# One-hot cross queries for half 0, its end in the third pass, and another set of half 1's maxima in the first pass

**Profiler page.** One profiled execution on the slowest core, in us unless ns is written; L12 is line 12 of the kernel. 1 busy time (PEld: TensorE's weight loads), 2 busy tenths in 40 slices (PEclk: granted clock), 3 DMA queues, 4 the chain that ended last, 5 costly groups with the idle time before them and its releaser, 6 DMA issues.

```text
span 1028.8 us, 16211 instructions
## 1 busy us (share of the span) xinstructions
PE 907.6 (88%) x6278; PEld 229.7 (22%) x6289; DVE 624.1 (61%) x1057; ACT 836.2 (81%) x969; POOL 84.9 (8%) x102
## 2 busy tenths in 40 slices
PE   7858884799999999999999989999999999998613
PEld 3423341111111122221121211211211111222302
DVE  6633386122222400024999965999992899998497
ACT  4524740699999999999999989999999999997140
POOL 4612552000000000010000000000000000000100
PEclk8955995799999999999999999999999999999766
DMA  4630512001001000003110110110110110110000
GB/s 107 156 100 24 146 47 54 14 24 36 24 25 35 20 25 1 1 24 70 36 35 25 32 28 21 36 35 25 36 32 24 36 31 17 35 32 1 0 0 21
DMA packets 54171, 37.78 MB, mean 37 GB/s; under 512 B 10428, under 2 KB 52864, under 8 KB 54080
## 3 DMA queue, kind: packets, MB, share of 16 engines
q1 hardware_dynamic: 51384, 31.60, 12.3%
q0 software_dynamic: 1632, 4.92, 1.8%
q10 hardware_dynamic: 1072, 0.15, 0.1%
HBM read 28.71 MB, written 7.87 MB: 36 GB/s over the span
## 4 chain that ended last, share of the span: by engine, by line
ACT 51%; issue 20%; PE 17%; DVE 6%; SPq 3%; DMA 2%; POOL 1%; POOLq 0%; another core or an unknown queue 0%; DVEq 0%
ACT PR L827 47%; PE ps L1488 5%; PE ps L1680 2%; SPq L225 2%; ACT PR L825 2%; PE ps L1465 2%; PE ps L1468 1%; ACT PR L786 1%; PE ps L1363 1%; DVE col L1214 1%; PE ps L1372 1%; PE ps L1445 1%; PE ps L1760 1%; DMA self_k_parts<-kpart 1%; SPq L216 1%
## 5 line engine op out<-in xcount | busy, mean ns | idle before, releaser
L827 ACT ACTIVATE PR<-ps 128x1024 f32<-128x1024 f32 x758 | 696.9, 1256 | 30.1 <-PE ps L1680 30.0
L1488 PE MATMUL ps<-PR,VC 128*18 128x512 f32 x3032 | 401.7, 602 | 0.9 <-ACT PR L827 0.8
L1680 PE MATMUL ps<-QQ,KX 50*128 50x512 bf16 x1516 | 276.8, 387 | 31.4 <-issue 17.5
L1680 PEld LDWEIGHTS ps<-QQ,KX 50*128 50x128 bf16 x1516 | 69.2, 93 | 412.8 <-ACT PR L827 370.7
L1025 DVE CUSTOM_DVE_ANT_0 ps<-ps,cmask 128x512 f32<-128x512 f32 (+3 forms) x128 | 60.8, 513 | 93.4 <-PE ps L1445 93.3
L1027 DVE TENSOR_REDUCE mx<-ps 128x1 f32<-128x512 f32 x64 | 42.7, 687 | 70.5 <-PE ps L1445 70.4
L1488 PEld LDWEIGHTS ps<-PR,VC 128*18 128x18 f32 x3032 | 50.9, 96 | 116.7 <-issue 99.9
L1445 PE MATMUL ps<-KS,QQ 48*128 48x512 bf16 (+1 forms) x192 | 55.1, 376 | 11.1 <-DVE mhigh L1025 3.6
L628 POOL TENSOR_SCALAR veps<-moments 128x4 f32<-128x4 f32 x4 | 1.0, 252 | 765.7 <-DVE moments L870 765.7
L1143 DVE TENSOR_SCALAR C<-ps 128x512 int32<-128x512 f32 x56 | 38.5, 687 | 34.7 <-PE ps L1697 34.7
L825 ACT ACTIVATE PR<-ps 128x1024 f32<-128x1024 f32 (+3 forms) x64 | 49.9, 977 | 4.5 <-PE ps L1468 4.5
(11 more groups left out here) (184 smaller groups left out, 804.7 us busy)
## 6 DMA issues: line engine op xcount, KB each, us to landing
KX<-ctx_k_parts SPq DMA_DIRECT2D x128, 72.0 KB
KX<-ctx_k_parts SPq DMA_DIRECT2D x128, 48.0 KB
ctx_k_parts<-cpart POOLq DMA_DIRECT2D x24, 192.0 KB, 3.1
C<-in_ctx SPq DMA_DIRECT2D x12, 256.0 KB, 3.1
KX<-ctx_k_parts SPq DMA_DIRECT2D x128, 24.0 KB
QQ<-q_parts SPq DMA_DIRECT2D x36, 64.0 KB
q_parts<-part SPq DMA_DIRECT2D x4, 384.0 KB, 2.7
self_k_parts<-kpart SPq DMA_DIRECT2D x4, 192.0 KB, 3.3
```

The source lines that it names most:

```text
L827: act.activation(PR[:, at, :, :], ps[:, b:b + 2, :], ACT.Exp, bias=BIAS0, scale=NATURAL).then_inc(s["x_exp"], 1)
L1488: last = mm(ps[32 * c:32 * c + 18, bank, lo:HALF], window, rows[c // 2][:, c % 2, lo:HALF], start=start and e == 0, stop=bool(stop and e = ...
L1680: last = mm(ps[:, b + a, :], KX[head_rows(a), j % 3, 2 * e + k, at:at + P], QQ[head_rows(a), qb, 4 * hb + 2 * e + k, :], start=True, stop= ...
```

**Old kernel.**

| | before |
|---|---|
| median of 3 runs | 1029.59 us (1023.2 to 1030.54) |
| the profiled execution, its span | 1030.63 us, 1028.8 us |
| granted TensorE clock, share of full | 0.926 |
| busy: PE, ScalarE, VectorE, GpSimd | 88%, 81%, 61%, 8% |
| ScalarE exponential of the cross passes (L827) | 758 instructions, 696.9 us |
| PE matmul of 48 x 512 bf16 (L1445), mean | 376 ns |
| half 0's cross queries' store begins; first cross scores | 166.40 us; 186.37 us |
| GpSimd begins the last chunk's third part (L616); half 0's query squares (L634) | 161.88 us; 164.22 us |
| last exponential ends | 944.84 us |

**Computes.**

```python
x = x + self_attention(layernorm(x))        # 1024 rows of 128, causal, 16 heads of 8
x = x + cross_attention(layernorm(x), ctx)  # ctx: 6404 rows of 128, 16 heads of 8
x = x + ffn(layernorm(x))

def self_attention(x):
    Q = (x @ W_dq) @ W_uq
    c = x @ W_dkv
    K, V = c @ W_uk, c @ W_uv
    return softmax(causal(Q K^T / sqrt(8))) V @ W_o
def cross_attention(q_in, ctx):
    q, k, v = q_in @ Wq / sqrt(8), ctx @ Wk, ctx @ Wv
    return softmax(q k^T) v @ Wo
def ffn(x):   # act_qdq: one scale for the whole tensor, from max |x|
    x = act_qdq(x)
    up, gate = act_qdq(x @ qdq(w_up).T), act_qdq(x @ qdq(w_gate).T)
    gate = act_qdq(gate * fixed_qdq_u16(sigmoid(gate)))
    return act_qdq(gate * up) @ qdq(w_down).T
```

**Change tried.** Half 0's cross queries: pairs 0 to 3 are laid out on PE by one-hot matmuls of the query parts and copied by ScalarE, pairs 4 to 7 still go through DRAM and are waited for only ahead of the second cross pass. The bound's maximum over partitions is made by one small PE matmul and a VectorE reduction in place of GpSimd's all-reduce. GpSimd takes half 0's query parts ahead of the last chunk's third part. PRE goes from 4 to 3: one set of 16 blocks of half 1's maxima (32 matmuls and reductions) leaves the front, and the first pass has 100 events at 11/6 of a place apart in place of 67 at 8/3. FIRST_V of the third pass goes from 8 to 17, so 28 groups are on VectorE in place of 29. Half 0's back transposes, projection, residual and row normalisation are in the third pass. In the tail only half 1 is left; its square root is on ScalarE, and GpSimd calls its all-reduce once on other data beforehand.

```diff
-PRE, PRE_UNITS = 4, 32
-
-
-SLOTS, HALF_GAP = 77, 12
-REDUCED_AT, TURNED_AT, OUT_AT = {16: 0, 32: 1, 60: 2}, {18: 0, 34: 1, 62: 2}, {40: 0, 56: 1}
+PRE, PRE_UNITS = 3, 32
+
+
+SLOTS, HALF_GAP = 73, 20
+REDUCED_AT, TURNED_AT, OUT_AT = {16: 0, 32: 1}, {18: 0, 34: 1}, {40: 0, 56: 1}
 
 SPREAD_PAIRS = 4
-HALF_STEPS = dict(back0=56, back1=57, attn_t=59, project=61, norm_t=64, query=66, norms=69)
-
-
-LATE_STEPS = dict(back0=8, back1=11, attn_t=14, project=17, norm_t=24, query=27, norms=32)
+HALF_STEPS = dict(back0=56, back1=57, attn_t=59, project=61, norm_t=64, query=66, norms=69, flag=71)
+
+
+LATE_STEPS = dict(back0=8, back1=11, attn_t=14, project=17, norm_t=24, query=27, norms=32, flag=36)
 WEIGHTS_BEHIND = (188, 192, 196)
 UNITS = NP
 BLK = 32
...
+FIRST_V, QUARTERS, VECTOR_LAG = (20, 17, 8), (0, 4, 8, 11), 30
+
+LAST_STEPS = dict(back0=14, back1=17, attn_t=20, project=23)
 
 
...
-        LATER_AT = [3 + 8 * m // 3 for m in range(len(LATER))]
+        LATER_AT = [3 + 11 * m // 6 for m in range(len(LATER))]
 
         def later_behind(n):
...
             if k:
-                return 2 * h + (name in ("back1", "project"))
+                return 2 + (name in ("back1", "project")) if h else 7
             if h:
                 return 6
-            return 4 if name in ("back1", "project", "query") else 3
+            return 4 if name in ("back1", "project", "query", "flag") else 3
 
...
                 sp.wait_ge(s["xq_stored"], 16 * h + 16)
-                fill_queries(sp, 1, xq_spread[h], h)
-
-            for c in range(4, 7):
-                load_chunk(c)
+                fill_queries(sp, 1, xq_spread[h], h, slice(0 if h else SPREAD_PAIRS, NP))
+
             shift_rows(0)
             for c in range(7, 10):
...
             cross_queries(0)
-            shift_rows(2)
 
             def slow_queries(qb, first):
...
                 load_keys(j, kx_loaded[j % 3])
-                if j == 4:
-                    shift_rows(3)
-                if j == 12:
-                    shift_rows(4)
+                if j in (4, 9, 14):
+                    shift_rows((4, 9, 14).index(j) + 2)
                 if j == 22:
                     cross_queries(1)
                 if j == 2 * KT // TILES + 2:
...
                 pool.tensor_tensor(csq[:, b, 0:n], cpart[:, b, 0, 0:n], cpart[:, b, 0, 0:n], ALU.mult).then_inc(s["k_sq"], 1)
+
+            def chunk_stored(c):
+
+                b, n = c % 2, chunk_rows(c)
                 pool.wait_ge(s["k_mid"], c + 1)
                 pool.tensor_tensor(cpart[:, b, 2, 0:n], crem[:, 0:n], cpart[:, b, 1, 0:n], ALU.subtract).then_inc(s["k_lo"], 1)
...
                 pool.wait_ge(s["xq_mid"], h + 1)
                 pool.tensor_tensor(part[:, 2, halves[h]], rem[:, halves[h]], part[:, 1, halves[h]], ALU.subtract).then_inc(s["xq_lo"], 1)
-                pool.wait_ge(s["bound_col"], h + 1)
-                pool.partition_all_reduce(col[:, 2 + h:3 + h], col[:, h:h + 1], P, ABSMAX).then_inc(s["bound_all"], 1)
 
             for c in range(NCH):
-                chunk(c)
+                chunk_parts(c)
+                chunk_stored(c)
             root(1, 0)
-            chunk(NCH)
+            chunk_parts(NCH)
             cross_half(0)
+            chunk_stored(NCH)
             root(1, 1)
             cross_half(1)
-            for h in range(2):
-                root(2, h)
+            root(2, 0)
+            pool.partition_all_reduce(col[:, 23:24], eps[:], P, ABSMAX)
             for k in range(5):
                 pool.wait_ge(s["am_col"], k + 1)
                 pool.partition_all_reduce(col[:, 9:10], col[:, 8:9], P, ABSMAX).then_inc(s["am_all"], 1)
...
                     self_unit(unit_behind(d))
+            for p in range(SPREAD_PAIRS):
+                act.wait_ge(s["spread_queries"], SPREAD_PAIRS + p + 1)
...
-            for h in range(2):
-                attention_copied(1, h)
+                if n == THIRD + LAST_STEPS["attn_t"] + 1:
+                    attention_copied(1, 0)
+            act.activation(junk[:, 0:1], eps[:], ACT.Sqrt).then_inc(s["junk"], 1)
+            attention_copied(1, 1)
+            act.wait_ge(s["junk"], 3)
+            act.wait_ge(ln[2]["var"], 2)
+            act.activation(std[:, 4:8], moments[:, 4:8, 1:2].rearrange("p t o -> p (t o)"), ACT.Sqrt, bias=eps[:]).then_inc(ln[2]["std"], 1)
 
...
 
-                dve.wait_ge(s["bound_all"], h + 1)
-                step(dve.tensor_scalar(col[:, 16 + h:17 + h], col[:, 2 + h:3 + h], -1.0 if force_exact else (SAFE / NATURAL) ** 2, None, ALU.is_gt))
+                dve.wait_ge(s["bound_row"], h + 1)
+                step(dve.reduce_max(col[0:1, 2 + h:3 + h], ps[0:1, half_bank(0, h, "flag"), 0:P], AX.X))
+                step(dve.tensor_scalar(col[0:1, 16 + h:17 + h], col[0:1, 2 + h:3 + h], -1.0 if force_exact else (SAFE / NATURAL) ** 2, None, ALU.is_gt))
                 dve.tensor_copy(flag[:, h:h + 1], col[0:1, 16 + h:17 + h]).then_inc(s["flag_ready"], 1)
 
...
                     dve.scalar_tensor_tensor(Y[k], GB[k], C3, V[k], ALU.add, ALU.mult).then_inc(s["v_exp"], 1)
                 next_bits(3)
 
+            def rows_max(h):
+
+                step(dve.tensor_reduce(col[:, 20 + h:21 + h], XN[:, 4 * h:4 * h + 4, :], AX.XY, ALU.max, apply_absolute_value=True))
+
...
                     pass_out(left)
+                    if left == 3:
+                        for a in range(2):
+                            attention_rows(1, 0, a)
+                        residual(1, 0)
+                        norm_rows(2, 0)
+                        dve.wait_ge(ln[2]["norm"], 1)
+                        rows_max(0)
                     left += 1
             for a in range(left, 6):
                 pass_out(a)
-            for h in range(2):
-                for a in range(2):
-                    attention_rows(1, h, a)
-            for h in range(2):
-                residual(1, h)
-            for h in range(2):
-                norm_rows(2, h)
+            for a in range(2):
+                attention_rows(1, 1, a)
+            residual(1, 1)
+            norm_rows(2, 1)
...
 
             dve.wait_ge(ln[2]["norm"], 2)
-            dve.tensor_reduce(col[:, 8:9], XN[:], AX.XY, ALU.max, apply_absolute_value=True).then_inc(s["am_col"], 1)
+            rows_max(1)
+            dve.reduce_max(col[:, 8:9], col[:, 20:22], AX.X).then_inc(s["am_col"], 1)
             scale_of(10, 11)
...
                         pe.wait_ge(fin[0]["attn"], 3)
+                elif h == 0:
+                    pe.wait_ge(s["x_out"], 2)
+                    if a:
+                        pe.wait_ge(fin[1]["attn"], 1)
                 bank = half_bank(k, h, f"back{a}")
...
                     query_norms(h)
+                if at == steps["flag"]:
+                    pe.wait_ge(s["bound_col"], h + 1)
+                    mm(ps[0:1, half_bank(0, h, "flag"), 0:P], col[:, h:h + 1], ident[:], start=True, stop=True).then_inc(s["bound_row"], 1)
 
             pe.wait_ge(s["identb_ready"], 1)
...
             def check_bound(qb):
 
-                pe.wait_ge(xq_spread[qb], 192)
                 pe.wait_ge(s["flag_ready"], qb + 1)
                 exact = pe.value_load(flag[0:1, qb:qb + 1], min_val=0, max_val=1)
                 with pe.If(exact > 0):
+                    pe.wait_ge(xq_spread[qb], 192)
+                    if qb == 0:
+                        pe.wait_ge(s["queries_copied"], 2 * SPREAD_PAIRS)
                     slow_scores(qb)
-
-            pe.wait_ge(s["m_reduced"], len(EARLY))
+                if qb == 0:
+                    pe.wait_ge(s["queries_copied"], 2 * SPREAD_PAIRS)
+                else:
+                    pe.wait_ge(xq_spread[1], 192)
+
             for event in CHUNK_STEPS[-2:]:
                 pe.wait_ge(*chunk_freed_by(*event))
-            pe.wait_ge(s["bound_col"], 1)
+            pe.wait_ge(s["xq_lo"], 1)
+            for p in range(SPREAD_PAIRS):
+                if p == 3:
+                    pe.wait_ge(s["queries_copied"], SPREAD_PAIRS + 1)
+                for m in range(3):
+                    last = mm(ps[:, 5 + p % 3, :], spread[1][:, m, p, :], part[:, m, halves[0]], start=m == 0, stop=m == 2)
+                last.then_inc(s["spread_queries"], 1)
+            pe.wait_ge(s["m_reduced"], len(EARLY))
             pe.wait_ge(s["zeros_spread"], 32)
             check_bound(0)
...
                 if a:
-                    pe.wait_ge(*((s["w_t_copied"], 3), (s["x_out"], 1), (s["self_out"], 3), (s["bound_col"], 2), (s["x_out"], 2))[a - 1])
+                    pe.wait_ge(*((s["w_t_copied"], 3), (s["x_out"], 1), (s["self_out"], 3), (s["flag_ready"], 2), (s["x_out"], 2))[a - 1])
...
                     pe.wait_ge(kx_loaded[j % 3], KLOAD * (j // 3 + 1))
+                if (g, k) == (SELF_LAST, 0):
+                    pe.wait_ge(xq_spread[0], 192)
...
                 if q == 0 and (j == 0 or not same_pass(j - 1)):
```

(56 more changed lines are left out.)

**Effect.** The kernel now needs 2.8% less time.

The kernel takes 999.11 us (median of 4 runs, 996.06 to 1002.51) against 1029.55 us, a ratio of 0.9716 (95% interval 0.9674 to 0.9759). Timed again beside the kernel before it takes 998.16 us, a ratio of 0.9719 (0.968 to 0.9758).

The account below looks back on a forecast made before the run. The prediction took the ring as bound by ScalarE, so gains could come only ahead of it and behind it. Front minus 13, ring plus 6 and tail minus 8 sum to minus 15: 1015 us, between 1007 and 1023.

Parts of the forecast that it names:

- the front: Stretch ahead of the ring, to the first exponential; forecast to shrink by 13 us.
- the first pass: First cross pass of the ring; moved maxima add 0.17 block a unit to PE, plus 2 us over 204 units.
- the tail: Stretch behind the ring's last exponential; forecast to shrink by 8 us.
- with the 5 us kept: Front, query store to first scores: one-hot matmuls replace the DMA round trip, flag and branch time stays; 20.0 becomes 10.1, minus 9.9.
- the set of maxima: Front: taking it out gains only 1 us, as it runs mostly on slots paced by others.
- GpSimd's order: Front: GpSimd squares and splits the queries ahead of the last chunk's store, minus 2.4 us.
- the ring: Cross scores, exponentials and products between front and tail, taken as bound by ScalarE; forecast to lose 6 us.
- One more group on ScalarE: Inside the ring: one more group goes to ScalarE, plus 1.8 us.
- half 0's end in the third pass: Ring, third pass: half 0's transposes, projection and one ScalarE copy, plus 2.5 us.
- The first all-reduce of GpSimd: Tail: calling it once beforehand takes most of the 3.66 us ahead of the first real one, minus 3.3.
- half 0's share: Tail: half 0's rows, residual, statistics and projection are gone, minus 4 us.
- The forecast's rival: First and third passes: transposes and extra maxima hold PE, ScalarE starves, plus 30 us, 1038 us; slower given 0.05.

**Why the prediction was wrong.**

The forecast was 1015 us, 15 less than before; the kernel takes 999 us. Direction and tail were right, the front was not.

- **Missed: the early loads. This is the largest error.** The sum for the front had no term for the order of the DMA queue, though the diff moves three loads of ctx ahead of the stores of the second half. In the kernel before, the load of chunk 4 is issued at 53.14 us and PE waits 9.57 us for it; in the kernel after it is issued at 33.62 us and the wait is gone. With the loads alone moved in the kernel before, it took 1019.68 us, ratio 0.9927 (0.9903 to 0.9951); with them alone put back in the kernel after, 1006.07 us against 999.11. Both say 7 us. The query projection started 9.1 us earlier; the 2 beyond 7 were not taken apart.
- **Wrong: "with the 5 us kept".** The forecast took the round trip of half 0's queries through DRAM out and left the 5.00 us in which PE reads the flag and branches, 10.1 us in all from the store to the first scores; it took 7.6. Most of the 5 are not kept, since the change also moves the wait for the queries behind the branch, which then runs while PE and ScalarE lay the queries out. With all queries through DRAM again, the first scores came 13.9 us after the store when the wait stood behind the branch, and 20.4 us with it ahead, 4.85 of them between landing and first scores. The one-hot way takes 7.6 us. So, with the set of maxima out of the front, the layout is worth 6.3 us and the order of wait and branch 6.5 (4.85, and 1.8 of a shorter landing that is not explained); the step from 20.0 to 7.6 us is 12.4 where 9.9 was forecast. With the set back in the front the one-hot way takes 14.4 us, so the 6.3 hang on that move as well. What is left of the branch is probably the 0.86 us between the last copy and the first scores: of what PE waits for before it reads the flag, ScalarE's first copy comes last, and from its end at 157.90 us to the first scores at 162.57 it is 4.67 us, again nearly the 4.85. No run tests that. The Trainium skill, in Runtime: NRT & Kernel Launch, Instruction fetch mechanics, says that a taken branch whose target lies outside the fetched window has to wait for a DMA of the target's code. The trace agrees as far as it goes: the only DMA packet within the 4.85 us, 0.02 MB, is on a queue of kind "instruction", 2.1 us behind the landing, and so it is within the 5.00 us of the kernel before. No run changed the branch itself, so that the fetch makes up the time is likely and not shown.
- **Right by the trace: GpSimd's order.** Squaring and splitting the queries ahead of the last chunk's third part was forecast at 2.4 us; from the projection's start to the store it took 7.6 us before (158.78 to 166.40) and 5.4 after (149.69 to 155.04), 2.3 less. No run puts the order back alone, but it is 7.6 us in both profiles with GpSimd's old order and 5.4 in all six with the new one.
- **Wrong: what the set of maxima does in the front.** Taking the set out was forecast to gain 1 us there and to cost 2 us in the first pass. Put back alone in the kernel after, the first exponential comes 7.6 us later (170.61 against 163.03) and the first pass takes 6.5 us less; the kernel took 1002.8 us, ratio 0.9755 (0.9711 to 0.9798). In the kernel before the last maxima ran while the queries were under way through DRAM (167 to 173 us, with the queries landing at 181.37), so there they cost the front little. Once that way is short they lie on the path. Moved on its own the set gains 1 us by the traces and 4 by the times, with overlapping intervals: that both stretches change by some 7 us is shown, what is left of it is not settled.
- **Mis-sized: the first pass.** It takes 5.3 us more, where 2 were forecast. The 2 came from a unit of 0.912 us in place of 0.902, for which no working is given; PE's busy 0.875 us a unit and 0.17 matmul of 376 ns would have made 0.94. In the middle of the pass, from 220 to 340 us, a unit takes 0.916 us (131 in 120 us), so the slope was near and the rest stands elsewhere. The waits of PE there, in the kernel after (us in total, times, longest), show a term that a sum over busy time does not have:

```profile
PE ps L1581 <- DVE wraw L942: 3.1, 1, 3.1
PE ps L1469 <- DVE mx L1042: 2.8, 5, 0.6
PE ps L1469 <- DVE mhigh L1040: 0.9, 2, 0.5
```

None of the three is in the first pass of the kernel before, nor in the kernel after with the set put back. The maxima now end five places later, VectorE comes late to the quantised weights that PE turns at a fixed place, and PE stands 3.1 us once; and with a maximum's matmul nearly every two places, PE waits 3.7 us for VectorE to free a bank of PSUM, its output memory. ScalarE, which sets the pace, waits 6.2 us for PE in this stretch, where it waited 1.8 before.
- **Mis-sized, the other way: the rest of the ring.** One more group on ScalarE and half 0's end in the third pass were forecast at 1.8 and 2.5 us; the rest of the ring takes 1.0 us less than before. PE's work for half 0 found room; why even the added group does not show wasn't taken apart.
- **Right: the tail.** Forecast 8, measured 8.4. The first all-reduce of GpSimd, ahead of which 3.66 us had no cause on the page, was called once beforehand, and now starts 0.1 us behind VectorE's maximum: 3.5 less, where 3.3 was forecast. From the last moments to the normalised rows it is 0.6 us with the square root on ScalarE, where it was 1.5: 0.8 less for 0.7. That leaves 4 for half 0's share, as forecast. These are readings of the two traces; no run puts a piece of the tail back alone.
- The forecast's rival, in which ScalarE starves and the ring loses 30 us, did not come: the ring lost 4.3.

The main cause of the measured 29 us is the front, 24.0 us shorter in the trace: 12.4 between the store of the queries and the first scores (one-hot layout, wait behind the branch, and the set of maxima out of the way, all three together), about 7 from the ctx loads issued 19.5 us earlier, 2.3 from GpSimd's order, and some 2 that were not taken apart. The tail's 8.4 less the ring's 4.3 bring 4 more.

**What to carry to other kernels.**

Read every moved line of a DMA queue as a change of its own, and look for the wait that it ends: three loads behind a long row of stores cost 7 us here, where the whole tail gained 8.4. Put a wait for data behind a branch and not ahead of it, so that the branch runs while the data are still on their way (4.85 us here). And what work costs where it stands is read beside what hides it: when the change takes the cover away (here a DMA round trip), price the work without that cover.

**What the runs showed of the hardware.**

- PE's granted clock falls from 1.00 to 0.50, its lower level of 1.2 GHz, between 50 and 65 us in all eight profiles, with the wait for ctx and without it. In the kernel before it falls within the ten microseconds in which PE was busy 0.57 us; in the kernel after it is 1.00 from 50 to 55 us, with PE busy 3.54 us of the 5, and 0.55 in the next 5, with PE busy 3.86 us. The first stretch of 5 us at 1.00 again starts at 100 us in the kernel before, at 90 us with the loads put back (whose wait of 12.28 us is the longer one), at 85 and 80 us in the two profiles of the kernel after, and at 95 us in the run with the wait behind the branch, which has no wait for ctx. So the length of the slow stretch does not follow from the wait alone. Eight value matmuls took 2.00 us at the lower level and 1.09 us at the upper one.
- The same kernel's front moves by several microseconds from run to run: the query projection of the kernel after started at 149.69 us in one profile and at 145.21 us in another, with the mean granted clock at 0.940 and 0.949.
- Reading a flag and branching took PE 4.85 to 5.00 us behind a landed DMA, while VectorE, from its own write of the same flag to its next instruction, idled 1.6 us. In the gaps of 4.85 and 5.00 us the one DMA packet is on a queue of kind "instruction", 2.1 and 2.5 us behind the landing.
- GpSimd stands 5.9 to 6.1 us ahead of its first all-reduce behind other work: 5.90 us in the front and 6.08 us in the tail of the kernel before, and 5.9 us ahead of the call made beforehand, at 616.2 us, in the kernel after, where it is hidden. The first real one there then starts 0.1 us behind the data.
